# An LSTM-like gated block after cross-attention: loads behind the first exponential, engine orders redone, W_lo of one output chunk on VectorE

## What was changed

ScalarE's two loads wait for its first exponential. The subtraction of W_lo is moved to VectorE for output chunk 0 and stays on GpSimd for chunk 1, with a semaphore for each. `normalise` is split in three (`reciprocal`, `normalise`, `normalise_again`), and `layernorm` takes one tile at a time. The orders of the lists of GpSimd, ScalarE, VectorE and TensorE are redone. The diff below has the functions and the first part of each list; in the later parts the same calls stand in another order, and on TensorE the count of fills (24) and of keep_warm products (36) is the same.

```diff
                 c = slice(oc * P, (oc + 1) * P)
-                lo(W_lo[:, :, q, c], W[:, :, q, c], W_hi[:, :, q, c], s_whi, KC, s_wlo)
+                lo(W_lo[:, :, q, c], W[:, :, q, c], W_hi[:, :, q, c], s_whi, KC, s_wlo[oc])
 
             def u_lo(k, q):
...
             deviation1(0, 2, TILES)
-            u_lo(0, 0)
-            t_mixed()
             deviation1(1)
             deviation2(0, 0)
             deviation2(0, 1)
-            w_lo(0, 0)
-            w_lo(0, 1)
-            w_lo(0, 2)
             w_lo(1, 0)
+            t_mixed()
+            w_lo(1, 1)
+            u_lo(0, 0)
+            w_lo(1, 2)
             deviation1(2)
-            w_lo(1, 1)
             deviation2(1, 0)
             deviation2(1, 1)
             u_lo(1, 0)
             u_lo(0, 1)
-            w_lo(1, 2)
             u_lo(1, 1)
             u_lo(0, 2)
-            w_head_lo(0)
             u_lo(1, 2)
             deviation2(2, 0)
-            w_head_lo(1)
+            w_head_lo(0)
             deviation2(2, 1)
             deviation1(3)
+            w_head_lo(1)
...
             nc.scalar.activation(warm[:], warm[:], ACT.Exp).then_inc(s_warm, 1)
+            act.wait_ge(s_warm, 2)
             act.dma_start(XX[:, 0, 1], xx[:, 0, 1]).then_inc(l_x[0, 1], 16)
             act.dma_start(U[:, :, 0:GATES], uT[:, :, 0:GATES]).then_inc(l_u, 16)
...
+            tc_copy(1)
+            t_copy(0)
             t_copy(1)
-            t_copy(0)
-            tc_copy(1)
+            exponentials(0, 0)
+            w_hi(0)
+            exponentials(0, 1)
+            w_hi(1)
+            probs_T_copy(0, 0, 2)
             t_rows_copy()
+            probs_T_copy(0, 2, TILES)
             t_hi()
-            exponentials(0, 0)
-            exponentials(0, 1)
-            probs_T_copy(0, 0, 2)
-            u_hi(0)
-            probs_T_copy(0, 2, TILES)
-            w_hi(0)
             exponentials(1, 0)
             exponentials(1, 1)
             h_hi(0, 0)
-            w_hi(1)
             probs_T_copy(1)
             probs_hi_again(1)
             h_hi(0, 1)
+            u_hi(0)
...
 
-            def normalise(s, a=0, b=TILES):
+            def reciprocal(s, a=0, b=TILES):
 
                 dve.wait_ge(s_exp, TILES * s + b)
                 nc.vector.reciprocal(row_rec[:, s, a:b], row_sum[:, s, a:b]).then_inc(s_rec, b - a)
+
+            def normalise(s, a=0, b=TILES):
+
                 dve.wait_ge(s_rec, TILES * s + b)
                 if s >= 2:
                     dve.wait_ge(s_pT, TILES * (s - 1))
-                rec = row_rec[:, s, a:b].unsqueeze(2)
-                nc.vector.tensor_tensor(probs_n[:, s % 2, a:b, 0:KEYS], probs[:, s, a:b], rec.to_broadcast([P, b - a, KEYS]),
-                                        ALU.mult).then_inc(s_pn, b - a)
-                if s > 0:
-                    nc.vector.tensor_tensor(probs_n[:, s % 2, :, KEYS:], probs[:, s, :, REST:],
-                                            rec.to_broadcast([P, TILES, AGAIN]), ALU.mult).then_inc(s_pn2, 1)
+                rec = row_rec[:, s, a:b].unsqueeze(2).to_broadcast([P, b - a, KEYS])
+                nc.vector.tensor_tensor(probs_n[:, s % 2, a:b, 0:KEYS], probs[:, s, a:b], rec, ALU.mult).then_inc(s_pn, b - a)
+
+            def normalise_again(s):
+
+                dve.wait_ge(s_rec, TILES * (s + 1))
+                if s >= 2:
+                    dve.wait_ge(s_pT, TILES * (s - 1))
+                rec = row_rec[:, s].unsqueeze(2).to_broadcast([P, TILES, AGAIN])
+                nc.vector.tensor_tensor(probs_n[:, s % 2, :, KEYS:], probs[:, s, :, REST:], rec, ALU.mult).then_inc(s_pn2, 1)
 
             def probs_lo(s):
...
 
-            def layernorm(s, h):
+            def layernorm(s, j):
 
                 if s >= 2:
                     dve.wait_ge(s_hT, upto(s - 2, 1))
-                dve.wait_ge(s_rstd2, TILES * s + 2 * h + 2)
-                for j in (2 * h, 2 * h + 1):
-                    nc.vector.tensor_scalar(H[:, s % 2, j], x_row(s, j), mv2[:, s, j, 0:1], rstd2[:, s, j:j + 1],
-                                            ALU.subtract, ALU.mult).then_inc(s_h, 1)
+                dve.wait_ge(s_rstd2, TILES * s + 2 * (j // 2) + 2)
+                nc.vector.tensor_scalar(H[:, s % 2, j], x_row(s, j), mv2[:, s, j, 0:1], rstd2[:, s, j:j + 1],
+                                        ALU.subtract, ALU.mult).then_inc(s_h, 1)
...
+            def w_lo(oc, q):
+
+                c = slice(oc * P, (oc + 1) * P)
+                dve.wait_ge(s_whi, KC)
+                nc.vector.tensor_tensor(W_lo[:, :, q, c], W[:, :, q, c], W_hi[:, :, q, c].bitcast(F32),
+                                        ALU.subtract).then_inc(s_wlo[oc], 1)
+
...
             w_centered(0)
+            bias_centered()
             w_centered(1)
-            bias_later()
             stats1(0, 0)
-            bias_centered()
             tc_copy(0)
             stats1(0, 1)
             score_max(0, 0, 2)
             max_scaled(0, 0, 2)
             score_max(0, 2, TILES)
-            t_lo()
             max_scaled(0, 2, TILES)
+            reciprocal(0, 0, 2)
             normalise(0, 0, 2)
+            reciprocal(0, 2, TILES)
             normalise(0, 2, TILES)
+            w_lo(0, 0)
             stats1(1, 0)
             stats1(1, 1)
             residual(0, 0)
+            stats2(0, 0)
             score_max(1)
-            stats2(0, 0)
             max_scaled(1)
             residual(0, 1)
             layernorm(0, 0)
+            layernorm(0, 1)
             stats2(0, 1)
+            bias_first()
+            reciprocal(1)
+            w_lo(0, 1)
             normalise(1)
             h_lo(0, 0)
-            bias_first()
+            normalise_again(1)
+            layernorm(0, 2)
+            layernorm(0, 3)
+            t_lo()
+            w_lo(0, 2)
             stats1(2, 0)
-            layernorm(0, 1)
+            score_max(2)
             probs_lo(1)
+            h_lo(0, 1)
             stats1(2, 1)
-            h_lo(0, 1)
             residual(1, 0)
-            score_max(2)
             stats2(1, 0)
             residual(1, 1)
+            max_scaled(2)
             stats2(1, 1)
-            max_scaled(2)
             layernorm(1, 0)
             layernorm(1, 1)
             state_keep(0, 0, 0)
+            layernorm(1, 2)
+            layernorm(1, 3)
+            reciprocal(2)
+            state_add(0, 0, 0)
             normalise(2)
-            state_add(0, 0, 0)
             state_sum(0, 0, 0)
+            state_keep(0, 0, 1)
             h_lo(1, 0)
+            normalise_again(2)
+            c_lo(0, 0, 0)
+            h_lo(1, 1)
+            state_add(0, 0, 1)
             probs_lo(2)
-            score_max(3)
-            h_lo(1, 1)
-            state_keep(0, 0, 1)
-            state_add(0, 0, 1)
             state_sum(0, 0, 1)
...
-            keep_warm(26, p_ring[0])
+            keep_warm(36, p_ring[0])
+            bias_mean()
             t_transposed(CW, 0, p_t, s_tps)
-            keep_warm(1, p_ring[0])
+            tc_transposed(0)
+            tc_transposed(1)
+            fill(2, p_rows, s_bc, 1)
             t_transposed(CW, 1, p_t, s_tps)
-            keep_warm(8, p_ring[0])
-            tc_transposed(0)
-            keep_warm(1, p_ring[0])
-            bias_mean()
-            tc_transposed(1)
+            scores(0, 0, 2)
+            fill(1, p_rows, s_bc, 1)
+            scores(0, 2, TILES)
+            fill(1, p_rows, s_bc, 1)
             t_rows()
-            fill(4, p_uc0, s_bc, 1)
-            scores(0, 0, 2)
-            fill(1, p_uc0, s_bc, 1)
-            scores(0, 2, TILES)
-            fill(7, p_uc0, s_bc, 1)
+            fill(9, p_uc0, s_bc, 1)
             u_c0(0, 0)
             u_c0(0, 1)
             probs_turn(0, 0, 2)
-            fill(1, p_rows, s_trc, 1)
+            fill(2, p_rows, s_trc, 1)
             u_c0(0, 2)
-            fill(1, p_rows, s_trc, 1)
+            fill(5, p_rows, s_trc, 1)
+            probs_turn(0, 2, TILES)
             attend(0, 0)
             scores(1)
-            probs_turn(0, 2, TILES)
-            fill(3, p_rows, s_trc, 1)
+            attend(0, 1)
             u_c0(1, 0)
-            attend(0, 1)
+            fill(2, p_rows, s_trc, 1)
             u_c0(1, 1)
-            fill(6, p_rows, s_trc, 1)
+            fill(2, p_rows, s_trc, 1)
             u_c0(1, 2)
-            fill(1, p_rows, s_trc, 1)
             h_turn(0, 0)
             scores(2)
             gate_h(0, 0, 0, 0)
+            gate_h(0, 0, 1, 0)
+            gate_l(0, 0, 0, 0)
             probs_turn(1)
-            gate_l(0, 0, 0, 0)
+            gate_wlo(0, 0, 0, 0)
             gate_h(0, 0, 2, 0)
+            h_turn(0, 1)
             gate_l(0, 0, 2, 0)
-            gate_wlo(0, 0, 0, 0)
+            gate_l(0, 0, 1, 0)
             gate_h(0, 0, 3, 0)
-            h_turn(0, 1)
-            gate_h(0, 0, 1, 0)
-            gate_l(0, 0, 1, 0)
+            gate_l(0, 0, 3, 0)
+            gate_wlo(0, 0, 3, 0)
+            gate_h(0, 0, 0, 1)
```

(176 more changed lines are left out.)

## The computation

```python
def xattn(p, q, W, b):            # p: layernorm(x); q: ctx (2, 77, 256)
    k = q @ W.T + b
    a = softmax(p @ k.T)          # 1024 x 77 for each step
    return relu((a @ q) @ W.T + b)

def ffn(x, ...):                  # x: layernorm of the sum
    c = in_c                      # one row for all
    for xt in x:                  # 2 steps
        f = sigmoid(xt @ wf.T + c @ uf.T + bf)
        i = sigmoid(xt @ wi.T + c @ ui.T + bi)
        g = tanh(xt @ wc.T + c @ uc.T + bc)
        c = f * c + i * g
    return tanh(x @ wo.T + c @ uo.T + bo)   # last c for both steps

x = x + xattn(layernorm(x), ctx, W, b)
out = x + ffn(layernorm(x), ...)
```

## The kernel as it stood

| what | value |
|---|---|
| time, median of 3 (lowest, highest) | 109.52 us (109.39, 110.02) |
| the profiled execution: its own time / its span in the trace | 109.62 us / 107.9 us |
| busy: PE, DVE, ACT, POOL | 98.9, 74.6, 50.1, 33.5 us |
| PE busy, 15 to 20 us; 20 to 25; 25 to 30 | 4.83, 4.87, 4.08 us |
| DVE busy, the same stretches | 3.80, 4.42, 5.00 us |
| PE busy, 35 to 60 us; 60 to 95 us | 24.83 of 25; 34.78 of 35 us |
| granted TensorE clock | 0.998 of full |
| share of the span in the chain that ended last | PE 73%, DVE 12%, DMA 7%, issue 2% |
| first x load issued (SyncE); ScalarE's first load issued | 1.70 us; 0.95 us |

### Profiler output for the unedited kernel

How to read it: one execution, slowest core, us unless ns; L and a number is a source line. 1 busy time by engine, 2 the same in 40 slices (tenths; PEclk the granted TensorE clock), 3 DMA queues, 4 the chain that set the end, 5 groups by cost and what they waited for, 6 DMA issues and landing times.

```text
span 107.9 us, 1910 instructions
## 1 busy us (share of the span) xinstructions
PE 98.9 (92%) x636; PEld 87.0 (81%) x636; DVE 74.6 (69%) x194; ACT 50.1 (46%) x107; POOL 33.5 (31%) x60
## 2 busy tenths in 40 slices
PE   6957999999699999999999899999999999999940
PEld 7656879988798986888788689899988888899930
DVE  0144678799997849999808699886890301988980
ACT  5021982765228956524457692263250604542540
POOL 5000607729275084673404202230040310000440
PEclk9999999999999999999999999999999999999999
DMA  3999989820000000000000000000002000331055
GB/s 43 289 407 417 422 273 349 270 79 0 0 6 3 0 0 3 0 0 0 0 6 0 0 0 0 0 9 0 0 0 97 0 0 6 113 130 49 0 194 194
DMA packets 5001, 9.06 MB, mean 84 GB/s; under 512 B 384, under 2 KB 3328, under 8 KB 4864
## 3 DMA queue, kind: packets, MB, share of 16 engines
q1 hardware_dynamic: 4576, 7.64, 20.3%
q10 hardware_dynamic: 416, 1.31, 3.5%
HBM read 6.85 MB, written 2.10 MB: 83 GB/s over the span
## 4 chain that ended last, share of the span: by engine, by line
PE 73%; DVE 12%; DMA 7%; issue 2%; ACT 1%; POOL 1%; SPq 1%; DVEq 0%; POOLq 0%; ACTq 0%
PE p_ring L1026 30%; PE p_ring L1078 10%; PE p_ring L1105 9%; DMA XX<-xx 7%; PE p_ring L1087 5%; PE p_scores L951 4%; PE p_slab L1004 3%; DVE H L666 2%; PE p_probsT L969 1%; DVE X L759 1%; PE p_slab L994 1%; PE p_scores L1129 1%; PE p_slab L993 1%; PE p_slab L1129 1%; DVE st L600 1%
## 5 line engine op out<-in xcount | busy, mean ns | idle before, releaser
L447 ACT ACTIVATE gate<-p_ring,bias 128x512 f32<-128x512 f32 x24 | 16.3, 692 | 21.8 <-PE p_ring L1087 15.2
L1026 PE MATMUL p_ring<-HT_hi,W_hi 128*128 128x512 f32 (+1 forms) x56 | 16.0, 370 | 0.0
L1026 PE MATMUL p_ring<-HT_lo,W_hi 128*128 128x512 f32 (+1 forms) x56 | 15.8, 369 | 0.0
L1026 PE MATMUL p_ring<-HT_hi,W_lo 128*128 128x512 f32 (+1 forms) x56 | 15.4, 364 | 0.0
L1026 PEld LDWEIGHTS p_ring<-HT_hi,W_lo 128*128 128x128 f32 x56 | 9.8, 189 | 1.7
L1026 PEld LDWEIGHTS p_ring<-HT_lo,W_hi 128*128 128x128 f32 x56 | 9.6, 189 | 1.7 <-DVE HT_lo L672 0.4
L1026 PEld LDWEIGHTS p_ring<-HT_hi,W_hi 128*128 128x128 f32 x56 | 9.3, 189 | 1.3 <-issue 0.2
L335 POOL TENSOR_TENSOR U_lo<-U,U_hi 128x256 fp32r<-128x256 f32 x8 | 6.0, 771 | 12.0 <-ACT U_hi L471 7.4
L694 DVE SCALAR_TENSOR_TENSOR add<-gate 128x512 f32<-128x512 f32 x8 | 5.5, 685 | 5.9 <-ACT gate L447 5.9
L433 ACT CAST HT_hi<-p_slab 128x512 fp32r<-128x512 f32 x8 | 4.6, 596 | 7.5 <-PE p_slab L1004 7.5
L462 ACT ACTIVATE head<-head 128x512 f32<-128x512 f32 (+1 forms) x10 | 5.4, 545 | 5.0 <-DVE head L734 3.6
(11 more groups left out here) (146 smaller groups left out, 234.4 us busy)
## 6 DMA issues: line engine op xcount, KB each, us to landing
XX<-xx SPq DMA_DIRECT2D x1, 1024.0 KB, 11.3
X<-x SPq DMA_DIRECT2D x2, 512.0 KB, 8.9
XX<-xT SPq DMA_DIRECT2D x2, 512.0 KB, 4.9
U<-uT ACTq DMA_DIRECT2D x1, 768.0 KB, 9.2
W<-wT SPq DMA_DIRECT2D x1, 768.0 KB, 9.5
out<-XX SPq DMA_DIRECT2D x3, 256.0 KB, 2.2
out<-X SPq DMA_DIRECT2D x3, 256.0 KB, 2.2
XX<-xx ACTq DMA_DIRECT2D x1, 512.0 KB, 4.9
```

Source lines behind the costliest of these rows:

```text
L447: nc.scalar.activation(gate[:, q, oc], p_ring[n % RING][:], ACT.Tanh, bias=bias[:, c:c + 1], scale=1.0 if q == 2 else 0.5).then_inc(s_act, 1)
L1026: last = mm(bank[:, half(h)], w[:, k, q, oc * P:(oc + 1) * P], ht[:, STEPS * g + t, k, half(h)], start=(start and k == 0), stop=(stop and ...
```

## On the chip

Run time went up by 0.91%.

The change makes the kernel slower by 0.9%: median 111.16 us over 9 executions against 110.11 us for the kernel before, ratio 1.0091 with a 95% interval of 1.0060 to 1.0122. The profiled execution, 113.62 us at a mean granted clock of 0.969, is the longest of the nine and is left out of the ratio with three others, so it is read here for what waits on what, and what costs time at full clock is read from variants.

A forecast was written before the change was run, and what follows sets the result against it. TensorE was taken to bound the kernel from about 31 us on. Start-up gains of 2.6 us less costs of 1.6 us, plus some 0.6 us from the second slab, made 1.6 us: 107.9 us, range 106.4 to 109.5.

The forecast's parts named there:

- The first load lands 0.7 us earlier: Start-up: with ScalarE's two loads behind its table load, the 7.87 us load shares the DMA engines later; gain 0.7 us.
- The bias out from behind the statistics, 0.3 us: Start-up: the centred bias leaves its place behind the first statistics, for which TensorE waited 0.8 us; gain 0.3 us.
- T_two and the table products leave the first softmax, 0.8 us: First softmax: T_two's 0.64 us on VectorE and three table products on ScalarE leave it; gain about 0.8 us.
- The wait of 0.9 us for the second half of H comes back, 0.8 us: Second layernorm pair: fewer W_lo subtractions on GpSimd and a changed order win back 0.8 of TensorE's 0.9 us wait.
- the price of the subtractions on VectorE: Start-up: VectorE takes on three W_lo subtractions, some 0.4 us each, partly hidden in a gap; cost 0.3 us.
- The casts hold the first attention product by up to 1.3 us: ScalarE: both W_hi casts, 0.83 us each, ahead of the first copy of transposed probabilities; cost up to 1.3 us.
- 0.6 us from the second slab's softmax: Second slab: its softmax is no longer delayed by the W_hi casts; gain some 0.6 us.
- Time can be won only before 31 us.: From about 31 us on TensorE is full and its matrix products stay as many; only the start-up chain can gain.
- The sentence on the other side: If the first load lands no earlier, casts and subtractions, 2.9 us, outweigh other gains: 110.5 us; slower given 0.14.

## Review

### Why the prediction was wrong

The prediction was 107.9 us, range 106.4 to 109.5, 1.5% faster; the change is 0.9% slower, in its nine executions never under 110.44 us. The main cause is the new order of the start-up: it starts the first scores earlier, but at full clock it takes 1.5 to 2.6 us more from there to the first transposed H (12.8 to 14.0 us instead of 11.36, in four profiles with fills over the idle stretch). TensorE's list makes the first slab's attention wait for products that read U, whose load the change puts off (it landed at 14.7 instead of 10.6 us), then for a copy of T_rows that now stands behind the first probabilities, then for fills. Behind that, the subtractions on VectorE and the addition of T_one beside the second half of H take back a gain of some 0.9 us. With the casts of W_hi put behind the copies, the subtractions back on GpSimd, the products that read U and one late transposition moved back, and fills over the idle stretches, the kernel ran at 0.9968 of the kernel before (0.9942 to 0.9994), by the two ratios 1.2% under the changed one. Two parts of this show in the time: the subtractions back on GpSimd (1.0141 to 1.0062, intervals that overlap slightly) and, with the products that read U already moved, the casts (1.0038 to 0.9968, intervals apart). How the rest divides is read from traces only.

- **The first load lands 0.7 us earlier.** Right: 0.8 us in the trace, and alone it made the kernel before about 0.5 us faster (ratio 0.9957, 0.9919 to 0.9994), though with idle stretches behind which most of its executions were slower.
- **The bias out from behind the statistics, 0.3 us.** Right: the scores started 1.03 us earlier, 0.78 of it the load.
- **T_two and the table products leave the first softmax, 0.8 us.** Failed. The softmax did get shorter: at full clock the first probabilities were ready 3.3 us behind the first scores instead of 3.9, at 13.10 us. But TensorE transposed them at 15.74, later than the 15.17 of the kernel before: as before, its list first has products that read U, and that load had been put off by the very wait that was counted as a gain (in the old order the same late U left 0.5 us of that gain). The copy of T_rows, moved on ScalarE with the table products, then kept TensorE waiting 1.0 us more. The first attention product came 8.8 us behind the first scores instead of 4.9. Moving the U products behind it made the transposition start at 13.23 us and the attention product at 16.77 instead of 18.53 us, yet the time stayed (ratio 1.0119 instead of 1.0141): they now stood ahead of the second attention product, behind which the first H came 2.59 us later in both.
- **The wait of 0.9 us for the second half of H comes back, 0.8 us.** Failed, and with it the price of the subtractions on VectorE, put at 0.3 us. The wait stayed at 1.0 us. The new order did bring the pair of layernorm operations forward, to 3.7 us behind the first pair instead of 4.55, but the pair took 2.10 us (1.39 in the kernel before), with GpSimd's 1.4 us addition of T_one moved beside it; VectorE was busy 4.94 of 5 us there. With the subtractions on GpSimd and that addition behind the pair, it took 1.58 us and the second half came 0.86 us sooner behind the first, at ratio 1.0062 instead of 1.0141: 0.33 us for the subtraction that had stood ahead, 0.52 us in the pair. The forecast counted GpSimd's relief and not what else had been put in its place. The Trainium skill, in "SBUF — State Buffer", section "SBUF: two separate sides", says that VectorE and GpSimd share one port pair, which a GpSimd operation and certain VectorE operations each hold alone for a whole instruction; that one layernorm operation took 1.37 us beside T_one's addition, and 0.41 us as the median of all of them, agrees, but no run here takes that addition alone away.
- **The casts hold the first attention product by up to 1.3 us.** Not in the changed kernel: with U late, ScalarE had finished the casts and sat idle 1.56 us until the first probabilities were transposed (full clock). Once the products that read U were out of the way, the casts did hold it: taking them back out (with 9 fills fewer) moved the first attention product 0.8 us closer to the first scores, and the ratio fell from 1.0038 to 0.9968.
- **0.6 us from the second slab's softmax.** Failed: at full clock its first exponential started at 22.18 us instead of 20.61, as everything behind the first attention product was later.
- **"Time can be won only before 31 us."** True of gains, but time was lost behind it: from slab 3's transposed probabilities to the last product 43.7 us instead of 42.97. TensorE there reached the second half of the last H 0.5 us before VectorE had it. With that transposition later the wait was gone and 0.14 us came back; the other 0.6 us are spread over the new orders and were not taken apart.
- **What was not thought of:** the moved fills. The same 24 fills and 36 warm products left 3.1 us of TensorE idle ahead of the first scores, and the clock fell to half. In the measured ratio this is not the loss (20 fills in the gap gave 1.0141, no better), but such stretches make the spread. The changed kernel's executions differed by 3.2 us and, taken again, by 7.5 us; with that gap alone filled, and waits of 1.5 and 1.0 us left, still by 8.6 us; with the waits for U and T_rows gone or filled too, by 0.7 to 1.0 us.

The sentence on the other side named 110.5 us by the casts and the subtractions outweighing the gains. Its condition did not come true, as the load did land earlier, and of its two costs the casts held nothing; that the measured time lies near its number is luck.

Still open: 12.40 us from scores to H in the best variant, against 11.36 in the kernel before. The first attention product is 0.46 us late there, the second another 0.78 us (4.46 us behind the first instead of 3.68), and H follows 0.20 us sooner. On TensorE the second product stands behind 12 products that read U, 5 fills and the second slab's scores; another order of these was not tried.

### What to carry to other kernels

Before counting a delayed load as a gain for the others, find the first reader of the delayed one in every engine's list: an engine that works in order passes the delay to all that stands behind. Moving the late products behind the operation that waited for them gives nothing if the path runs on through the same engine's list; another place for them, behind the path's last operation there, was not tried here. Work moved to a full engine costs about its own length on the path (0.33 us for a subtraction of 0.39 us here), and the engine it left may get other work that runs beside the same operations (0.52 us here). After any reordering of a start-up, look for the idle stretches of TensorE first and put the fills where these are now, not where they were.

### What the runs showed of the hardware

TensorE's clock, full in the 5 us before, fell to its lower level behind idle stretches of 3.5, 3.1, 2.1 and 1.9 us (mean clocks of 0.50 to 0.62 over a full 5 us at or behind them), and not in the profiles whose longest idle was 0.8 to 1.5 us. Behind the idle of 1.9 us it stayed at 0.50 from 20 to 30 us although TensorE was busy 5.00 of 5 us there. The same kernel in one execution kept the clock and in another did not, and one kernel's executions differed by up to 8.6 us: a profile of one execution with such a gap says little about the median.
